# Cross-attention and mixture of experts on one core: order of the k factors, pieces of X, k doubled in token rows, x scaled first

## The diff under test

GpSimd takes the factors of k at the end of its round instead of at the start, in chunks of at most eight tiles with rounds of their own. X and ctx are loaded in pieces of four tiles from tile 16 on, in rounds 2 to 5 of the queue; the constants of the feed-forward layer follow in round 8 instead of 6. GpSimd copies the 64 columns of k beside themselves (times one), so that one transpose of 128 columns takes the place of two matmuls of 64. ScalarE scales x (`XK`) at the start of its round, ahead of `ZT` and `Z`.

```diff
-        QKR = keep(at, "QKR", [P, 2, QK], f32)
+        QKR = keep(at, "QKR", [P, 2, QK + KV], f32)
-        csq = keep(at, "csq", [P, 16 * KV], f32)
+        csq = keep(at, "csq", [P, 8 * KV], f32)
+        unit = keep(at, "unit", [P, 1], f32)
...
-        X_CHUNKS = [(0, 1), (1, 4), (4, 8), (8, 16), (16, TILES)]
-        RK_AT = (-2, -1, 2, 6, 9)
+        X_CHUNKS = [(0, 1), (1, 4), (4, 8), (8, 16), (16, 20), (20, 24), (24, 28), (28, TILES)]
+        RK_CHUNKS = {-2: (0, 1), -1: (1, 4), 1: (4, 8), 4: (8, 16), 7: (16, 24), 8: (24, TILES)}
+        RK_AT = list(RK_CHUNKS)
... (sync)
-                if isinstance(t, int) and t == 4:
-                    load_x(4)
-                if isinstance(t, int) and t == 6:
+                if isinstance(t, int) and 2 <= t < 6:
+                    load_x(t + 2)
+                if isinstance(t, int) and t == 8:
                     load_ffn_constants()
... (gpsimd, start of a round)
-                if isinstance(t, int) and t in RK_AT:
-                    c = RK_AT.index(t)
-                    lo, hi = X_CHUNKS[c]
-                    pool.wait_ge(ssq_done, c + 1)
-                    pool.tensor_tensor(rk[:, lo:hi, 0], ssq[:, lo:hi], neghalf[:, lo:hi], ALU.pow).then_inc(rk_done, 1)
... (gpsimd, end of a round)
-                        pool.tensor_tensor(halves(QKR[:, q, :])[:, :, h, :], halves(rp[:, 0, :])[:, :, h, :],
+                        pool.tensor_tensor(halves(QKR[:, q, 0:QK])[:, :, h, :], halves(rp[:, 0, :])[:, :, h, :],
                                            halves(rp[:, 1, :])[:, :, 1 - h, :], ALU.add).then_inc(summed, 1)
+                    pool.wait_ge(summed, (u + 1) * 2)
+                    pool.tensor_tensor(QKR[:, q, QK:QK + KV], QKR[:, q, D:QK], unit[:, :].to_broadcast([P, KV]), ALU.mult).then_inc(k_doubled, 1)
+
+                if isinstance(t, int) and t in RK_AT:
+                    c = RK_AT.index(t)
+                    lo, hi = RK_CHUNKS[t]
+                    pool.wait_ge(ssq_done, c + 1)
+                    pool.tensor_tensor(rk[:, lo:hi, 0], ssq[:, lo:hi], neghalf[:, lo:hi], ALU.pow).then_inc(rk_done, 1)
... (scalar: these lines move from behind ZT and Z to the start of the round)
+                if active(t, -1):
+                    u, q = t + 1, (p + 1) % 2
+                    act.wait_ge(shift_done, t + 2)
+                    after(act, roped, (u - 1) * 2)
+                    act.activation(XK[:, q, 0:D], X[:, u, :], ACT.Identity, bias=shift[:, p, 0:1], scale=rstd[:, p, 0:1]).then_inc(xhat_done, 1)
... (tensor)
-                    for nh in range(NH):
-                        last = pe.matmul(qk_ps[nh * S:(nh + 1) * S, 2 * P:3 * P], QKR[:, q, D:QK], ident[:, :], start=True, stop=True)
-                    last.then_inc(qk_transposed, 1)
+                    pe.wait_ge(k_doubled, u + 1)
+                    pe.transpose(qk_ps[:, 2 * P:3 * P], QKR[:, q, D:QK + KV], ident[:, :]).then_inc(qk_transposed, 1)
... (vector)
-                    lo, hi = X_CHUNKS[c]
+                    lo, hi = RK_CHUNKS[t]
+                    for i, (first, _) in enumerate(X_CHUNKS):
+                        if lo <= first < hi:
+                            dve.wait_ge(x_in[i], 32)
-                        for c, (lo, _) in enumerate(X_CHUNKS):
+                        for c, (lo, _) in enumerate(RK_CHUNKS.values()):
                             if u == lo or (t == LOOP0 - 1 and lo > LOOP0):
                                 dve.wait_ge(rk_done, c + 1)
```

More of the change, by code:

```diff
@@ L185, in xattn_moe_kernel @@
         mixb = mix_ps[:, 256:320].bitcast(bf16)
-        x_in = [sem(f"x_in{i}") for i in range(5)]
+        x_in = [sem(f"x_in{i}") for i in range(8)]
         ident_in, rope_in, attc_in, wout_in, ws_in, rc_in, gb_in = (
@@ L196, in xattn_moe_kernel @@
         rstd_done, xhat_done, khat_done = sem("rstd_done"), sem("xhat_done"), sem("khat_done")
-        shift_done, summed = sem("shift_done"), sem("summed")
+        shift_done, summed, k_doubled = sem("shift_done"), sem("summed"), sem("k_doubled")
         qk_transposed, roped, q_copied, kbd_done = sem("qk_transposed"), sem("roped"), sem("q_copied"), sem("kbd_done")
@@ L373, in _ @@
             pool.memset(neghalf[:, :], -0.5).then_inc(setup_pool, 1)
-            pool.wait_ge(setup_pool, 1)
+            pool.memset(unit[:, :], 1.0).then_inc(setup_pool, 1)
+            pool.wait_ge(setup_pool, 2)
             def body(t, p, i2):
-                if isinstance(t, int) and t in RK_AT:
-                    c = RK_AT.index(t)
-                    lo, hi = X_CHUNKS[c]
-                    pool.wait_ge(ssq_done, c + 1)
-                    pool.tensor_tensor(rk[:, lo:hi, 0], ssq[:, lo:hi], neghalf[:, lo:hi], ALU.pow).then_inc(rk_done, 1)
                 if active(t, 1):
@@ L505, in body @@
                     act.activation(Z[:, q, :], X[:, u, :], ACT.Identity, bias=shift[:, p, 1:2], scale=rstd[:, p, 1:2]).then_inc(z_done, 1)
[L507 to L511, removed]
                 if isinstance(t, int) and t == -1:
```

## The computation

```python
x = x + _L0_xattn_ref(_layernorm(x), ctx_512, ctx_512, ...)   # x: 64 x 64 x 256, ctx: 64 x 64 x 64
# inside, for q = layernorm(x), k = v = ctx:
q = _rms_norm(q, q_norm_w)              # x * rsqrt(mean(x*x) + EPS) * w
k = _rms_norm(k, k_norm_w)
q = q * cos + _rotate_half(q) * sin     # after the split into heads of 16
k = k * cos + _rotate_half(k) * sin
scores = jnp.einsum("bgnqd,bgkd->bgnqk", qg, k) * scale   # causal mask, softmax, times v
...
x = x + _L0_ffn_ref(_layernorm(x), ...)  # top 2 of 16 experts, and a shared expert
```

## Baseline

| | |
|---|---|
| time, median of 3 runs | 351.26 us (347.44 to 351.38) |
| the profiled execution: its own time, its span | 350.11 us, 348.0 us |
| TensorE matmul busy | 302.8 us (87%) |
| VectorE, ScalarE, GpSimd busy | 235.9, 208.4, 189.6 us |
| mean granted clock of TensorE | 0.936 of full speed |
| GpSimd KA, line 388 | 32 times, mean 1039 ns |
| GpSimd QKR, line 411 | 64 times, mean 602 ns, 5.7 us idle before |
| VectorE rp, line 1055 | 64 times, mean 502 ns, 10.1 us idle before |

### Profiler output for the unedited kernel

The page is one execution under the profiler, slowest core; times in us unless marked ns, Lnnn a source line. Parts: engine busy times, 40 slices in busy tenths (PEclk is TensorE's granted clock), DMA queues, the critical chain, the costliest instruction groups (busy, mean ns, idle before and its releaser), DMA issues.

```text
span 348.0 us, 9503 instructions
## 1 busy us (share of the span) xinstructions
PE 302.8 (87%) x3023; PEld 209.7 (60%) x3023; DVE 235.9 (68%) x680; ACT 208.4 (60%) x448; POOL 189.6 (54%) x248
## 2 busy tenths in 40 slices
PE   6467859929999999999999999899999989999940
PEld 5345546716666666667666665355555668999930
DVE  3656775866888888898888643296999536555530
ACT  2443845927889888889898855778454243333310
POOL 2537445465566566575575411435557837786571
PEclk9586996967999999999999999999999999999995
DMA  6800662111222122122122211279674857999542
GB/s 183 246 3 3 171 201 58 48 36 33 51 54 65 44 60 65 38 66 66 38 66 66 54 54 62 91 204 256 71 83 51 106 94 208 295 284 227 62 46 30
DMA packets 55001, 34.29 MB, mean 99 GB/s; under 512 B 30080, under 2 KB 51952, under 8 KB 54976
## 3 DMA queue, kind: packets, MB, share of 16 engines
q1 hardware_dynamic: 48640, 26.49, 27.6%
q0 software_dynamic: 6336, 7.47, 14.6%
HBM read 19.01 MB, written 14.94 MB: 98 GB/s over the span
## 4 chain that ended last, share of the span: by engine, by line
PE 45%; DVE 13%; issue 12%; DMA 12%; POOL 10%; ACT 3%; DVEq 1%; SPq 1%; POOLq 1%; ACTq 0%
PE PS L754 12%; DMA out<-YE,idx_out 10%; PE PS L683 5%; PE PS L825 4%; PE PS L717 3%; POOL QKR L411 3%; DVE MX L984 3%; PE PS L689 3%; POOL rstd L402 2%; PE PS L832 2%; PE PS L732 2%; PE PS L655 2%; PE PS L666 2%; PE PS L657 2%; DVE stats L1005 2%
## 5 line engine op out<-in xcount | busy, mean ns | idle before, releaser
L402 POOL TENSOR_TENSOR rstd<-var_in,neghalf 128x2 f32<-128x2 f32 (+1 forms) x40 | 27.0, 675 | 65.8 <-DVE negmean L1045 64.5
L984 DVE TENSOR_REDUCE MX<-PS 128x8 bf16<-128x512 f32 x64 | 43.8, 684 | 8.6 <-PE PS L689 8.6
L754 PE MATMUL PS<-ZT,WS 128*112 128x512 f32 (+1 forms) x96 | 44.4, 600 | 0.0
L411 POOL TENSOR_TENSOR QKR<-rp 128x160 f32<-128x160 f32 x64 | 37.2, 602 | 5.7 <-DVE rp L1055 5.1
L732 PE MATMUL PS<-WO,OT 128*128 128x256 f32 x128 | 38.0, 422 | 0.5 <-issue 0.5
L388 POOL TENSOR_TENSOR KA<-KBD,pmask 64x512 bf16<-64x512 f32 x32 | 33.2, 1039 | 9.0 <-DVE KBD L1065 9.0
L689 PE MATMUL PS<-KA,QA 128*128 128x256 bf16 x128 | 26.2, 288 | 12.6 <-POOL KA L388 11.8
L1055 DVE TENSOR_TENSOR rp<-XK,turn 128x320 f32<-128x320 f32 x64 | 29.4, 502 | 10.1 <-ACT XK L511 9.8
L551 ACT ACTIVATE PT<-PS 128x1024 f32<-128x1024 f32 x32 | 32.2, 1005 | 4.9 <-PE PS L739 4.9
L465 POOL DMA_INDIRECT out<-YE,idx_out x16 | 25.1, 1571 | 12.4 <-DVE YE L1253 4.3
L683 PE MATMUL PS<-PT,VBD 128*32 128x128 f32 x512 | 27.4, 282 | 4.4 <-DMA VBD<-ctx 2.5
(11 more groups left out here) (187 smaller groups left out, 685.1 us busy)
## 6 DMA issues: line engine op xcount, KB each, us to landing
W<-w SPq DMA_DIRECT2D x16, 352.0 KB, 4.4
z_rows<-Z SPq DMA_DIRECT2D x32, 128.0 KB, 1.7
out<-X SPq DMA_DIRECT2D x32, 128.0 KB, 1.7
out<-ZT POOLq DMA_DIRECT2D x12, 256.0 KB, 5.6
VBD<-ctx SPq DMA_DIRECT2D x128, 8.0 KB, 2.0
X<-x SPq DMA_DIRECT2D x1, 2048.0 KB, 11.8
W<-w SPq DMA_DIRECT2D x16, 112.0 KB, 4.4
X<-x SPq DMA_DIRECT2D x1, 1024.0 KB, 5.9
```

The costliest lines, as they stand in the source:

```text
L402: pool.tensor_tensor(rstd[:, q, lo:hi], var_in[:, q, lo:hi], neghalf[:, lo:hi], ALU.pow).then_inc(rstd_done, 1)
L411: pool.tensor_tensor(halves(QKR[:, q, :])[:, :, h, :], halves(rp[:, 0, :])[:, :, h, :], halves(rp[:, 1, :])[:, :, 1 - h, :], ALU.add).then ...
L754: last = pe.matmul(B[bank][0:hi - lo, :], WS13[:, c, lo:hi], ZT[:, c, cols], start=(c == 0), stop=(c == 1))
L984: dve.tensor_reduce(MX[:, q, nh * 8:(nh + 1) * 8], max_ps.rearrange("p (a k) -> p a k", k=S), AX.X, ALU.max).then_inc(done, 1)
```

## Timing with the edit

Faster: a run takes 4.0% less time than it did.

The changed kernel takes 335.94 us (median of 4 runs, 334.35 to 336.65) where the kernel before takes 349.95 us (median of 4, 347.44 to 351.38): ratio 0.9601, 95% interval 0.9526 to 0.9676. That is 14.0 us off; 337 us were predicted, in a range of 331 to 343. The two profiled executions span 348.0 and 333.8 us.

The account below looks back on a forecast made before the run. Each round of the software pipeline was taken to cost its longest loop of waits, not an engine's busy time. 351.3 - 10 (early rounds) - 4 (steady rounds) = 337 us, range 331 to 343.

Parts of the forecast that it names:

- The early rounds are held by GpSimd's order, and about 10 us go there: Early rounds: GpSimd takes k's factors before KA, which TensorE awaits; factors last saves about 11 us, 10 us after charges.
- The factors late in the first rounds and the sums in three chunks cost 1 us net: First rounds: VectorE's squares and sums stay, in three chunks of eight, and later-ending factors hold VectorE; 1 us net charged.
- In the steady rounds 0.2 us a round go, 4 us: Steady rounds: XK first and k doubled more cheaply on TensorE save 0.2 us a round over some 20 rounds, 4 us.
- The loop of waits through ZT, Z and XK: Steady rounds: a loop over rp, QKR, transposes, ZT, Z, XK; with XK first, rp (waiting 0.47 us) is no longer on it.
- the path over QKR, TensorE, QT and KBD: Steady rounds: the remaining two-round loop, also through negmean; shrinks by about half of the 0.44 us that doubling k takes.
- The copy of k on GpSimd hides behind the first transposes: GpSimd's round: the added copy, an estimated 0.35 us, hides behind the first transposes.
- The stages behind start earlier by the same amount: Stages behind the steady rounds: they start earlier by the time saved before them.
- The strongest way to the other side: First rounds: longer GpSimd round, copy plus factors behind QKR, delays KA; little won, 350 us; chance within 2% was 0.10.

## Review

### Why the prediction came out right, and which of its steps did not

The main cause of the gain is the place of the factors of k (`rk`) in GpSimd's round. Before, GpSimd stood at `rk` until VectorE had squared and summed in the same round (4.30 and 4.87 us of idle in rounds 6 and 9), KA, the expanded keys, stood behind it, and TensorE behind KA, up to 6.31 us. Round 2 had the same hold:

```profile
25.57 1.02 POOL L382 TENSOR_TENSOR rk<-ssq,neghalf 128x4 f32<-128x4 f32 x1 [4.91 <-DVE ssq L1016]
```

With that order alone put back into the changed kernel it took 344.05 us instead of 335.94; with that order alone changed in the kernel before it took 340.14 instead of 348.10. Either way it is 8 of the 14 us; the rest came with the chunks of eight, their rounds, the pieces of X and the later load of the feed-forward constants. With X in one piece again the changed kernel took 336.48 us, so no share of the pieces is seen; the others were not separated. Without the changes to ScalarE's order and to the doubling of k, the kernel took 334.05 us: they gave nothing that can be measured.

The points of the prediction, one by one:

- *The early rounds are held by GpSimd's order, and about 10 us go there.* Right in mechanism, small in size: 12.8 us by the begin of round 10. Two terms were left out. Round 2 has the same hold: GpSimd waited 4.91 us for the sums of four tiles before it, TensorE then waited 3.82 us for KA, and from round 1 to round 2 GpSimd took 9.09 us before and 4.53 after. And the sum priced only the waits: after them TensorE ran at 1.2 GHz (mean granted clock 0.65 and 0.62 in the stretches behind the two waits), so that two groups of matmuls took 1.24 and 2.08 us where they take 0.73 and 1.13, 1.5 us more in these two groups alone, in each of rounds 6 and 9. One term was too large: `rk`'s own 1.65 and 2.91 us were counted as gone, and KA was to start when KBD is ready. But `rk` at the end of a round still stands in front of the next KA: in round 5 after, KBD had ended at 38.89 us and KA began at 41.23, right behind `rk`.
- *The factors late in the first rounds and the sums in three chunks cost 1 us net.* Somewhat too little: QKR of round 1 came 1.4 us later, and the sums of eight tiles in round 4 stand on the chain that ended last with 1.5 us. From round 2 to round 5 the changed kernel gave 1.7 us back (17.72 us against 16.06 before), but not for the sums: without the copy of k, and with the same sums, that stretch took 14.75 us. The larger holds covered all of it.
- *In the steady rounds 0.2 us a round go, 4 us.* This step failed: 0.07 us a round, 1.4 us in the loop. The loop of waits through ZT, Z and XK was indeed opened (`rp` waits for XK no more), though the doubling by one matmul opened it as well with XK left behind Z (0.2 us of such waits between 80 and 170 us, 6.3 with both undone); and the prediction saw that QKR would stay behind `shift`. What it took for the next bound, the path over QKR, TensorE, QT and KBD, did not shrink by the 0.2 us saved on TensorE in every round: sixteen rounds took 5.11 to 5.21 us, 5.14 on average, but three took 5.6, in which VectorE's KBD, on the chain of work that ended last, lasted 0.79 or 0.80 us beside QKR instead of 0.42. That KBD alone makes these rounds slow is not shown (the round in which it lasted 0.62 us took 5.11), and even without the three the gain would have been under 3 us.
- *The copy of k on GpSimd hides behind the first transposes.* It does in most of the loop: TensorE waited 1.7 us in total for it between 80 and 170 us. It does not in the first rounds: with two matmuls and no copy round 10 began 2.8 us sooner. There the copy stands in front of `rk` and KA, and in the stretch from 26 to 32 us the granted clock was 0.55 with it and 1.00 without (and 1.00 too with the copy kept but `rk` first again, so the copy costs this only where it meets `rk` last). The loop, 2.9 us slower without the doubling, only makes up for that: in all the doubling gives nothing.
- *The stages behind start earlier by the same amount.* Right: 14.2 us earlier at round 29, 14.2 us at the end.

So the 14 us that were predicted came out at 14.0 by luck: two errors, 2.8 us too little in the early rounds and 2.6 us too much in the steady ones, nearly cancelled. (The last microsecond between 337 and 335.94 is the time before, 351.3 in the sum and 349.95 here.) The strongest way to the other side, a longer GpSimd round that delays KA, was real but small: waits of 1.0 to 1.7 us.

### What to carry to other kernels

An engine that takes its work in a fixed order turns one instruction that is needed late, but waits for something of the same round, into a wait for everybody behind it: move it behind what others wait for, and make its input a round ahead. Price such a hold with the slow clock that follows it on TensorE, and count it in every round where it stands, the first one too. Opening one loop of waits in a steady round is worth only the distance to the next loop, and on that next loop two engines may hold each other up; read it from a run, with the other parts of the change undone.

### What the runs showed of the hardware

VectorE's KBD and GpSimd's QKR, which run side by side in each round, trade time. In the kernel before KBD took 0.42 or 0.43 us in each round of the loop and the two QKR 1.26 us or close to it; in the changed kernel's slow rounds the two QKR took 0.99 and KBD 0.79 (114.09 and 114.58), and between them 1.18 and 0.62 (119.68 and 119.86). Where they overlapped there, the pair never had both its short times.

```profile
127.99 0.42 DVE L1065 TENSOR_TENSOR KBD<-QT,gmask 128x256 f32<-128x256 f32 x1
```

This is KBD in a round of before, beside the two QKR that took 1.26 us from 127.53; the second of them began at 128.02, 0.03 us behind KBD, and took 0.78 us where the first took 0.52. The Trainium skill, "SBUF — State Buffer", section "Who interferes with whom", says that a VectorE instruction with two SBUF inputs contends with a GpSimd instruction that reads SBUF, and that the order of issue decides who is held up. The trace agrees: in that round KBD came first and QKR was held; the KBD that starts at 114.58 in the changed kernel, 0.02 us behind the second QKR, took 0.36 us more than the 0.43 us that it took at 55.44 in the kernel before, with no QKR beside it.

TensorE's clock was lost behind short waits too. In the changed kernel TensorE waited 0.85, 0.79 and 1.72 us between 18 and 25 us, and ran from 26 to 32 us at a granted clock of 0.55; later, with waits of 1.0 to 1.3 us between full rounds, it stayed at 1.00. Without the changes to ScalarE's order and to the doubling, waits of 0.79 and 0.71 us in the same place left it at 1.00. Which of the waits brought it down is not shown. The Trainium skill, "TensorE: Matmul & The Clock Gate", Part 1, says that the gate goes by how busy the engine has been recently and knows two levels; the trace agrees: stretches here show 0.50 and 1.00, and the same group of matmuls at 1.24 and 0.73 us.

GpSimd's power grew with the columns: 0.57 us for one, 0.86 for three, 1.02 for four, 1.65 for eight and 2.91 for sixteen, so that a longer chunk of factors holds what stands behind it longer.
